# q and k parts in a shared PSUM bank, another issuer for the maxima, another order around search and sums

### What is the reference?

```python
xn = layernorm(x)                                  # (8, 256, 128)
q, k, v = split(xn @ W1 + b1)                      # 16 heads of 8
w = softmax(causal(q @ k.T / sqrt(8)))
attention = (w @ v) @ Wp + bp
scores = softmax(xn @ wg)                          # 2048 tokens, 8 experts
top, index = top_k(scores.T, 512)                  # 512 tokens for each expert
h = silu(r @ w1) * (r @ w3)                        # r = xn[index] * top
ffn = zeros.at[index].add(h @ w2)
out = x + attention + ffn
```

### What was edited?

q and k of batches 2 to 7 were projected into `gate_ps`, a batch every four steps from step 1; now batch n + 2 is projected in step 0 of batch n into `misc_ps`, and its parts are made in steps 0 to 3. Loads of the parts are issued one part a step. SP instead of ACT issues the maxima's DMA. DVE settles the search bit, and finds an expert's tokens, ahead of the step's maximum. On PE the use of `misc_ps` stands ahead of `pv`. The experts' stages from scaling to scattering come one step earlier. The first three adds of the sums stand behind the loop. Table stores, residual copies and the first weights move to other steps of SP.

```diff
-        FIRST_EXPERT = 26
+        FIRST_EXPERT = 25
         SPACING = 7
-        FIND, SCALE, TURN, GATE_UP, GATED, DOWN, SCATTER = -3, 5, 6, (7, 9), (8, 10), 11, 12
-        QK_EVERY, QK_FIRST = 4, 1
-        def qk_at(n, s, after):
-            b, r = divmod(STEPS * n + s - QK_FIRST - after, QK_EVERY)
-            return b + 2 if r == 0 and 0 <= b < B - 2 else None
+        FIND, SCALE, TURN, GATE_UP, GATED, DOWN, SCATTER = -2, 5, 6, (7, 9), (8, 10), 11, 12
...
+            if s == 0:
+                return [("q", n + 2)] if n + 2 < B else []
...
-        SUM_STEPS = (STEPS * B - 2, STEPS * B - 1)
...
-            def load_qk(n, half):
+            def load_part(n, half, i):
                 sp.wait_ge(parts_out[n % 2], 16 * PARTS * (n // 2 + 1))
                 heads = slice(8 * half, 8 * half + 8)
                 k = qk_dram[n, 1].rearrange("j (a d h) t -> a d j (h t)", a=2, d=D)[half]
-                for i in range(PARTS):
-                    rows = slice(i * PARTS * D, (i + 1) * PARTS * D)
-                    if n < 2 and half == 0 and i == PARTS - 1:
-                        sp.wait_ge(mask_up[n], 2)
-                    q = qk_dram[n, 0, i].rearrange("(a d h) t -> a d (h t)", a=2, d=D)[half]
-                    sp.dma_start(q_aug[rows, n % 2, heads].rearrange("p h t -> p (h t)"),
-                                 q.unsqueeze(1).broadcast_to([D, PARTS, 8 * S])).then_inc(qk_in[n % 2][half], 16)
-                    sp.dma_start(k_aug[rows, n % 2, heads].rearrange("p h t -> p (h t)"),
-                                 k).then_inc(qk_in[n % 2][half], 16)
+                rows = slice(i * PARTS * D, (i + 1) * PARTS * D)
+                if n < 2 and half == 0 and i == PARTS - 1:
+                    sp.wait_ge(mask_up[n], 2)
                 if n >= 2:
+                    sp.wait_ge(tr_full, STEPS * (n - 2) + HALF_STEPS * (half + 1))
+                q = qk_dram[n, 0, i].rearrange("(a d h) t -> a d (h t)", a=2, d=D)[half]
+                sp.dma_start(q_aug[rows, n % 2, heads].rearrange("p h t -> p (h t)"),
+                             q.unsqueeze(1).broadcast_to([D, PARTS, 8 * S])).then_inc(qk_in[n % 2][half], 16)
+                sp.dma_start(k_aug[rows, n % 2, heads].rearrange("p h t -> p (h t)"),
+                             k).then_inc(qk_in[n % 2][half], 16)
+                if n >= 2 and i == PARTS - 1:
                     sp.dma_start(q_aug[KS:KM, n % 2, heads],
                                  zero16[:].unsqueeze(1).broadcast_to([PARTS, 8, S])).then_inc(qk_in[n % 2][half], 16)
+            def load_maxima(n, half):
+                sp.wait_ge(misc_free, MISC[f"m{half}", n] + 1)
+                sp.dma_start(q_aug[KS:KM, n % 2, 8 * half:8 * half + 8], mT[:]).then_inc(m_in, 16)
...
-                load_qk(n, 0)
-                load_qk(n, 1)
+                for i in range(PARTS):
+                    load_part(n, 0, i)
+                if n == 1:
+                    load_maxima(0, 0)
+                for i in range(PARTS):
+                    load_part(n, 1, i)
...
+            TABLE_STEPS, COPY_STEPS, WEIGHT_STEPS = (1, 3, 5, 9), (10, 11, 21, 22), (17, 19)
             for n in range(B):
                 for s in range(STEPS):
-                    for i in range(PARTS):
-                        if qk_at(n, s, 2 + i) is not None:
-                            store_qk(qk_at(n, s, 2 + i), i)
-                    if n + 2 < B and s in (5, 11):
-                        sp.wait_ge(tr_full, STEPS * n + s + 1)
-                        load_qk(n + 2, s // 6)
+                    if maxima_at(n, s, 2):
+                        batch, half = maxima_at(n, s, 2)
+                        load_maxima(batch, half)
+                    if n + 2 < B and 2 <= s < 2 + PARTS:
+                        store_qk(n + 2, s - 2)
+                    if n + 2 < B and 6 <= s < 6 + PARTS:
+                        load_part(n + 2, 0, s - 6)
+                    if 1 <= n < B - 1 and s < PARTS:
+                        load_part(n + 1, 1, s)
                     g = STEPS * n + s
-                    if 1 <= g < 1 + CHUNKS:
-                        store_table(g - 1)
-                    elif g < 1 + 2 * CHUNKS and g > 0:
-                        copy_residual(g - 1 - CHUNKS)
-                    elif g in (1 + 2 * CHUNKS, 2 + 2 * CHUNKS):
-                        load_experts(g - 1 - 2 * CHUNKS)
+                    if g in TABLE_STEPS:
+                        store_table(TABLE_STEPS.index(g))
+                    if g in COPY_STEPS:
+                        copy_residual(COPY_STEPS.index(g))
+                    if g in WEIGHT_STEPS:
+                        load_experts(WEIGHT_STEPS.index(g))
...
             def second_part(n):
-                act.wait_ge(rest_up, 2 * n + 2)
+                if n < 2:
+                    act.wait_ge(rest_up, 2 * n + 2)
+                else:
+                    act.wait_ge(misc_free, MISC["q", n] + 1)
...
                     take(key, mT[:], misc_ps[:].bitcast(BF16)[0:PARTS * HEADS // 2, 0:S])
-                    act.wait_ge(misc_free, MISC[key] + 1)
-                    act.dma_start(q_aug[KS:KM, i % 2, 8 * half:8 * half + 8], mT[:]).then_inc(m_in, 16)
...
+                elif what == "q":
+                    act.wait_ge(misc_full, MISC[key] + 1)
+                    first_part(i, misc_ps[:, 0:S], misc_ps[:, S:2 * S])
...
-                    b = qk_at(n, s, 1)
-                    if b is not None:
-                        act.wait_ge(qk_ps, b + 2)
-                        first_part(b, ff_ps[0][:, 0:S], ff_ps[0][:, S:2 * S])
-                    if qk_at(n, s, 2) is not None:
-                        second_part(qk_at(n, s, 2))
+                    if s == 2 and n + 2 < B:
+                        second_part(n + 2)
...
-                                             op1=ALU.subtract).then_inc(rest_up, 1)
+                                             op1=ALU.subtract).then_inc(rest_up if n < 2 or i == 0 else misc_free, 1)
...
+                    for k in bits_at(n, s)[:1]:
+                        settle_bit(k)
+                    if expert_at(n, s, FIND) is not None and STEPS * n + s > SLOT_META:
+                        find_tokens(expert_at(n, s, FIND))
                     if nat_at(n, s):
                         max_unit(*nat_at(n, s))
-                    for k in bits_at(n, s)[:1]:
-                        settle_bit(k)
-                    if qk_at(n, s, 1) is not None:
-                        rest(qk_at(n, s, 1), ff_ps[0][:, 0:S], ff_ps[0][:, S:2 * S])
-                    if qk_at(n, s, 3) is not None:
-                        last_part(qk_at(n, s, 3))
+                    if s == 1 and n + 2 < B:
+                        rest(n + 2, misc_ps[:, 0:S], misc_ps[:, S:2 * S])
+                    if s == 3 and n + 2 < B:
+                        last_part(n + 2)
...
-                    if expert_at(n, s, FIND) is not None:
+                    if expert_at(n, s, FIND) is not None and STEPS * n + s <= SLOT_META:
                         find_tokens(expert_at(n, s, FIND))
-                    if g in SUM_STEPS:
-                        add_sums(SUM_STEPS.index(g))
-            add_sums(2)
             take_o(B - 1, 1)
+            for i in range(3):
+                add_sums(i)
...
-                made = 2 + sum(qk_at(*divmod(g, STEPS), 0) is not None for g in range(SPREAD + 1))
-                pe.wait_ge(rest_up, 2 * made)
+                pe.wait_ge(gate_step, 2)
...
                         pe.wait_ge(meta_up, 1)
-                        pe.wait_ge(rest_up, 2 * B)
...
+                elif what == "q":
+                    use(key)
+                    project_qk(i, misc_ps[:, 0:S], misc_ps[:, S:2 * S]).then_inc(misc_full, 1)
...
+                    for key in misc_uses(n, s):
+                        fill_misc(key)
                     if s == 1 and n > 0:
                         pv(n - 1, 3)
                     if s in (4, 7, 10):
                         pv(n, s // 3 - 1)
-                    for key in misc_uses(n, s):
-                        fill_misc(key)
                     for k in bits_at(n, s)[1:]:
                         count_bit(k)
                     if expert_at(n, s, FIND) is not None:
...
                         turn_rows(expert_at(n, s, TURN))
                     if expert_at(n, s, DOWN) is not None:
                         down(expert_at(n, s, DOWN))
-                    b = qk_at(n, s, 0)
-                    if b is not None:
-                        if b == 2:
-                            pe.wait_ge(gate_step, 2)
-                        if STEPS * n + s > SPREAD:
-                            pe.wait_ge(meta_up, 1)
-                        pe.wait_ge(rest_up, 2 * b)
-                        project_qk(b, ff_ps[0][:, 0:S], ff_ps[0][:, S:2 * S]).then_inc(qk_ps, 1)
```

### What does the profiler show before the change?

How to read it: one execution, slowest core, us unless ns; L and a number is a source line. 1 busy time by engine, 2 the same in 40 slices (tenths; PEclk the granted TensorE clock), 3 DMA queues, 4 the chain that set the end, 5 groups by cost and what they waited for, 6 DMA issues and landing times.

```text
span 255.2 us, 5109 instructions
## 1 busy us (share of the span) xinstructions
PE 204.9 (80%) x1871; PEld 136.9 (54%) x1871; DVE 162.3 (64%) x459; ACT 124.9 (49%) x277; POOL 100.7 (39%) x104
## 2 busy tenths in 40 slices
PE   6686658887967748879989997999969979999614
PEld 2375335554634526654756766576655746757302
DVE  4996875673867648863769686657884668471041
ACT  8562345665677123642355553455535454557400
POOL 6830060000000201550078688846878278634500
PEclk9795557799999675986999999799997999999955
DMA  6124444538634102430345565625564363221364
GB/s 187 31 62 130 132 138 124 154 95 266 192 105 140 33 21 62 128 118 19 96 88 115 120 137 119 126 37 113 108 158 81 76 146 45 28 29 12 33 188 141
DMA packets 30076, 26.37 MB, mean 103 GB/s; under 512 B 3460, under 2 KB 27172, under 8 KB 29988
## 3 DMA queue, kind: packets, MB, share of 16 engines
q1 hardware_dynamic: 23988, 21.53, 28.4%
q0 software_dynamic: 5632, 4.33, 13.0%
q10 hardware_dynamic: 432, 0.20, 0.3%
HBM read 18.29 MB, written 8.45 MB: 105 GB/s over the span
## 4 chain that ended last, share of the span: by engine, by line
issue 43%; POOL 24%; PE 11%; DMA 10%; DVE 7%; ACT 2%; SPq 1%; POOLq 1%; ACTq 0%; DVEq 0%
POOL expert_sum L544 12%; POOL xg L532 8%; DMA expert_sum<-y_sb,tok_index 5%; PE gate_ps L1289 2%; DMA sums<-expert_sum 2%; PE gate_ps L1298 2%; DMA xg<-token_table,tok_index 1%; DVE xn L766 1%; PE pv_ps L1248 1%; PE up_ps L1291 1%; DMA k_aug<-qk_parts 1%; DVE stats L758 1%; DVE result L1009 1%; PE misc_ps L1322 1%; SPq L372 1%
## 5 line engine op out<-in xcount | busy, mean ns | idle before, releaser
L671 ACT ACTIVATE probs<-tr_ps 128x512 f32<-128x512 f32 x96 | 56.5, 596 | 44.8 <-PE tr_ps L1227 21.2
L879 DVE TENSOR_REDUCE row_m<-nat_ps 128x2 f32<-128x512 f32 (+1 forms) x96 | 64.7, 684 | 16.5 <-PE nat_ps L1204 11.1
L544 POOL DMA_INDIRECT expert_sum<-y_sb,tok_index x32 | 51.4, 1607 | 42.1 <-ACT y_sb L650 32.4
L532 POOL DMA_INDIRECT xg<-token_table,tok_index x32 | 32.0, 999 | 25.1 <-DVE tok_index L981 15.9
L1248 PE MATMUL pv_ps<-probs,v_aug 128*32 128x128 f32 (+1 forms) x512 | 29.1, 347 | 0.5 <-ACT probs L671 0.5
L1015 DVE SCALAR_TENSOR_TENSOR silu<-tanh_g,gate_ps 128x512 f32<-128x512 f32 x16 | 11.0, 687 | 22.6 <-ACT tanh_g L685 22.6
L1202 PE MATMUL nat_ps<-k_aug,q_aug 72*128 72x128 bf16 x128 | 23.7, 236 | 1.0 <-DVE row_m L879 0.7
L1204 PE MATMUL nat_ps<-k_aug,q_aug 128*128 128x128 bf16 x128 | 23.8, 237 | 0.0
L1222 PE MATMUL tr_ps<-q_aug,k_aug 75*128 75x128 bf16 x128 | 22.6, 229 | 0.0
L1220 PE MATMUL tr_ps<-q_aug,k_aug 128*128 128x128 bf16 x128 | 22.5, 228 | 0.0
L554 POOL TENSOR_TENSOR rank_e<-rank,sel_exp 128x1024 bf16<-128x1024 f32 x1 | 1.9, 1895 | 49.9 <-DVE taken L943 49.9
(11 more groups left out here) (202 smaller groups left out, 367.0 us busy)
## 6 DMA issues: line engine op xcount, KB each, us to landing
q_aug<-qk_parts SPq DMA_DIRECT2D x48, 96.0 KB
k_aug<-qk_parts SPq DMA_DIRECT2D x48, 96.0 KB
qk_parts<-qk_parts_sb SPq DMA_DIRECT2D x24, 128.0 KB, 2.1
w_sb<-w SPq DMA_DIRECT2D x24, 128.0 KB
token_table<-xn SPq DMA_DIRECT2D x4, 272.0 KB, 3.3
x_nat<-x SPq DMA_DIRECT2D x4, 256.0 KB, 3.5
expert_sum<-x SPq DMA_DIRECT2D x4, 256.0 KB, 3.6
xg<-token_table,tok_index POOLq DMA_INDIRECT x32
```

Of the source, the lines that this page charges most:

```text
L532: pool.indirect_dma_start(out=xg[:, e % 2, s, :], out_offset=None, in_=table[:, :], in_offset=bass.IndirectOffsetOnAxis(ap=tok_index[:, e, ...
L544: pool.indirect_dma_start(out=acc[:, :], out_offset=bass.IndirectOffsetOnAxis(ap=tok_index[:, e, s:s + 1], axis=0), in_=y_sb[:, e % 2, s, ...
L671: act.activation(probs[:, s % 6, :], tr_ps[s % 2][:], ACT.Exp).then_inc(exp_up, 1)
L879: dve.tensor_reduce(dst, nat_ps[v % 2][:].rearrange("p (h k) -> p h k", h=heads), AX_X, ALU.max).then_inc(nat_max, 1)
```

### What were the times without the change?

| what | value |
|---|---|
| time, median of 3 runs (lowest, highest) | 255.83 us (255.03, 256.81) |
| the profiled execution: its own time, its span | 257.12 us, 255.2 us |
| busy: PE, DVE, ACT, POOL | 204.9, 162.3, 124.9, 100.7 us |
| PE busy in 50 to 67, 67 to 84, 84 to 101 us | 14.34, 12.15, 12.07 of 17 us |
| PE busy in 135 to 152, 169 to 186, 203 to 220 us | 16.99, 16.41, 15.16 of 17 us |
| idle of DVE ahead of L1009 (the sums' first add), once | 11.6 us |
| DMA issue of the maxima on ACT (L628), 16 times, median | 0.728 us |
| `rank_e` (L554, step 21 of the loop) starts at | 87.79 us |

### What was expected?

It took the serial search until step 20, TensorE from about 135 us, and VectorE's adds at the end as bounds: 255.8 - 3.9 - 1.5 - 4 + 2 = about 248; predicted 248.0 us, range 243.0 to 253.0.

### What happened to the run time?

Run time went up by 2.1%.

The changed kernel takes 260.72 us (median of 10 runs, 259.56 to 262.77) against 256.46 us of the kernel before beside it (10 runs, 252.98 to 262.53): a ratio of 1.021, 95% interval 1.016 to 1.027. It is slower, by about 2%, and the forecast was 248. The ratio is taken between the fast runs of both, and the profiled execution of the kernel before, at 257.12 us, is one of its slower ones.

The account below looks back on a forecast made before the run.

Parts of the forecast that it names:

- 3.9 from the end: End of kernel: VectorE's expert adds moved behind the loop let the last add start near 248.6, about 3.9 us saved.
- 1.5 from earlier experts: Experts' stages one step earlier: last scatter and sums land about one step, 2 us, earlier; counted as 1.5 us.
- 4 from the search: Serial search until step 20: shorter steps, four q and k makings and ScalarE's DMA issues gone; 4 us saved.
- 2 for q and k made later: Four q and k makings return where TensorE is full, some waiting for the shared bank: 2 us lost.
- The forecast ring of count, settling, maximum and filler: Search steps: settling first, filler matmuls waiting for the maximum; about 1.95 us a step instead of about 2.2.
- The way to slower that was named: Shared bank: maxima's turn waits for q and k to be read, 2 us in six batches; 261 us, slower 0.06.

### Why was the prediction wrong?

The prediction was 248 us, 3.9 from the end, 1.5 from earlier experts and 4 from the search, less 2 for q and k made later. The kernel took 260.72 us, against 256.46 before.

The step that failed: "Experts run one step earlier, so the last scatter, and with it the sums, should come about one step, 2 us, earlier". The move was taken as free. Counted from the exponential of step 95, the sums did land 1.5 us earlier, but that step itself came 8.1 us later, so they landed at 252.64 us instead of 246.07. Scaling, turning (transposing the scaled rows on TensorE), gate, up, down and scattering moved a step earlier, while the ranks, TensorE's products from which VectorE finds the next expert's tokens, kept their step. So TensorE's ranks and VectorE's finding and scaling now stand in one step, right ahead of the one in which TensorE turns the rows; before, a step lay between the ranks and that turn. The bank that holds the ranks (`up_ps`) is also the one that the turned rows are written to, so the turn must wait for the finding in any case. Besides, the ranks lost the 2.0 us of down products that used to stand behind them on TensorE and cover the finding.

This is the main cause of the measured loss, and it was shown. With the stages put back a step later, and all else of the change kept, the kernel took 238.88 us, 21.8 less. With ranks, finding and stages all a step later, so that the ranks stay in the scaling's step, it took 258.64: there one step of distance between ranks and scaling makes 19.8 us. With the stages left early and the ranks and the finding of experts 1 to 7 a step earlier, it took 246.13: here the same step of distance makes 14.6 us (the last two runs were on another chip than the first).

The other half of the cause is that the change also put the finding ahead of the maximum on VectorE, for which the prediction had no term. VectorE ran its instructions in the order written: it stood 15.5 us in 7 waits for ranks, with the maximum and the scaling behind them (in one of these waits, 4.56 us long, the scores for the maximum were there 1.9 us before the ranks). With the finding put back behind the maximum and the scaling, and the stages left early, the kernel took 245.65 us. With the stages later, the finding's place made no difference (238.88 us ahead, 239.18 behind). So neither edit alone explains the loss: the early stages make the ranks late, and the order makes everything on VectorE wait for them.

How 7 waits become 22 us: between steps 24 and 85 TensorE was idle for 23.7 us (147.60 less 123.94 busy), with the stages later 9.7 (125.71 less 116.00). That is 14.0 us. The other 7.9 are TensorE's own work, which took 123.94 instead of 116.00 us for almost the same matmuls (1164 and 1160 recorded); the mean granted clock of the stretch was 0.93 against 0.99, so more of it ran at 1.2 GHz instead of 2.4, in the kernel whose TensorE stood idle more. The Trainium skill ("TensorE: Matmul & The Clock Gate", Part 1: The HAM clock gate) says that the throttled clock is the default and that activity releases it. The trace of the changed kernel agrees: behind an idle stretch the granted clock was 0.52 from 121 to 124 us, with TensorE busy for 2.93 of these 3 us, and 1.00 from 125 to 130.

Point by point, the rest:

- The end: forecast 3.9 us for adds that come after the loop; from the last step's exponential to the end 12.3 us instead of 16.2, so 3.9. That the number agrees is luck. The adds took 4.3 us less, as reckoned (2.1 us from the first to the last, not 6.4), but the stores, now all behind the adds, gave 2.0 us back (4.7 us from the last add's start to the end, not 2.7), which the forecast left out; the 1.5 us by which the sums landed earlier after step 95 filled the gap. With the stages put back a step later this end took 13.8 us, so the late adds alone are worth about 2.4.
- The search: forecast 4 us; step 21 came 6.3 us earlier, step 24 11.7 us earlier. The forecast ring of count, settling, maximum and filler is there, and 20 steps of the search took 1.90 us each instead of 2.17. The term was too small, since q and k of batch 7 had also stood in the chain that ranks and places the tokens behind the search, where VectorE waited 3.54 us for them. This is read from the traces; no run took these parts back one by one.
- The whole: without the early stages the sum would have been some 249.5 us, and the kernel took 238.88, so the terms of the gain were too small together, chiefly that of the search.
- The makings of q and k moved to where TensorE is full, and the shared bank: priced at a loss of 2 us. With the stages later, the stretch that now holds four of the makings took 125.7 us against 129.1 before. What the bank costs by itself was not measured; it is not what made the kernel slow.
- The way to slower that was named, a chain through the shared bank in which the maxima's turn of step 2 waits for q and k of step 1 to be read, is there, but small by itself: TensorE's waits for that reading were 6.3 us between steps 24 and 85 of the changed kernel and 2.8 in the whole run with the stages later, under the same use of the bank. With ranks, finding and stages all a step later they were 1.9 us, and the kernel took 258.64 us all the same, so the loss does not need them. The 261 us that this way would have given lies near the measured time by accident.

Still open: with the ranks a step earlier, too, and the stages left early, the kernel took 246.13 us, not 238.9, though the distance is the same. Between steps 24 and 85 it is 6.3 us slower (132.0 against 125.7); TensorE's waits for q and k to be read from the shared bank, 4.8 us against 2.8 in the whole run, are up to 2.0 of that. The rest may hang on which attention steps the early stages share; that is a guess, as no run was made for it.

### What carries over to other kernels?

When stages are shifted in a software pipeline, write down for each pair of stages that hand data over how many steps lie between them, and what work of the other engine stands between them inside a step; a shift that leaves one stage behind changes both. An instruction that waits for another engine's work late in the same step belongs at the end of its engine's step, not at its head, unless its input is a step old. A gain that the trace shows for one part of a change is no evidence for the other parts: here the same diff held some 17 us of gain (238.88 against 255.55 us before) and 21.8 of loss (260.72 against 238.88).

### What did the runs show of the hardware?

Some waits of TensorE cost more than their length, as the granted clock fell behind them. Next to the kernel with the stages put back a step later, 14.0 us more idle time on TensorE in the stretch of the experts came with 7.9 us more for almost the same matmuls. Windows of the changed kernel around one wait, which ended at 120.56 us, and one of the kernel with the stages later (the number third from the end is the granted clock):

```profile
118.00:121.00 3.00, 0.27 (x2) 0.12 (x2) 2.93 (x8) 0.82 (x3) 2.39 (x3) 1.00 0.65 132
121.00:124.00 3.00, 2.93 (x14) 2.26 (x15) 1.93 (x4) 1.91 (x4) 2.48 (x2) 0.52 0.43 91
```

```profile
100.00:212.00 112.00, 105.64 (x1032) 72.81 (x1030) 82.61 (x172) 60.96 (x125) 71.34 (x55) 1.00 0.52 111
```

From 100 us on, the changed kernel fell to half the clock five times in the stretch of the experts, each time within 1.5 us of the end of a wait of TensorE (waits that ended at 120.56, 137.26, 157.57, 192.53 and 211.77 us); the kernel with the stages later did not fall once from 100 to 212 us. The length of one wait does not settle it: behind the wait of 2.22 us that ended at 176.13 us the clock stayed at 1.00, and behind one of 0.99 us, at 137.26, it fell.

Nor does the sum of idle time tell it. With the finding put back behind the maximum, TensorE was idle for 15.9 us of that stretch (131.80 less 115.95) at a mean granted clock of 0.98; in the profiled kernel before it was 11.1 us at 0.94 (in its runs of 254.55 to 257.91 us the clock of the whole span was 0.856 to 0.878, with the stages later 0.899 to 0.912). What went with the lower clock was the mean length of the recurring wait ahead of the turn of the rows: 1.4 to 2.2 us in the kernel before (8.3 us in 6 waits), the changed one (11.7 in 7) and the one with ranks, finding and stages all a step later (13.1 in 6), with 0.94, 0.93 and 0.93; 0.6 to 0.8 us with the stages later (3.3 in 5), with the finding behind (4.7 in 6), with the ranks and the finding earlier (3.0 in 5) and with stages and finding both put back (2.6 in 4), with 0.99, 0.98, 0.97 and 0.98. That is read from seven windows; no run changed the length of this wait alone.
